# Expert up-projections: 96 + 96 rows against 128 + 64 rows, with the two 64-row rests in different halves of the array

## The chip, the cores and the metric

The kernel runs on one core of one Trainium2 chip. The metric is the device time of one execution in microseconds; before the change its median of three runs is 3272.94 us.

TensorE (PE in the profile) multiplies: it loads a stationary operand (a weight load, PEld in the profile) and then streams the columns of a moving operand past it. ScalarE is ACT, VectorE is DVE, GpSimd is POOL, and SyncE (SP) issues most of the DMAs.

## The reference, cut to what matters

The model embeds image patches, adds text tokens, runs a bidirectional selective scan over 32 sequences of 274 tokens of width 192, and then a mixture of 8 experts that sends each token to one expert. The change is in the experts alone:

```python
def _L0_ffn_ref(hidden_states, router_w, router_b, w1, w2, w3):
    route = jax.nn.softmax(hidden_states @ router_w + router_b, axis=2)
    max_prob = jnp.max(route, axis=2).reshape(-1, 1)
    max_ind = jnp.argmax(route, axis=2).reshape(-1)
    ...
        oe = jax.nn.silu(xe @ w1[e]) * (xe @ w2[e]) @ w3[e]
    ...
    out = out.astype(jnp.bfloat16) * max_prob
```

`w1[e]` and `w2[e]` are the up-projections, 192 x 512 each, and `w3[e]` is the down-projection, 512 x 192. All are float32.

## The kernel before, in words

The program has two stages. The first and by far the longest embeds the patches and runs the scan, batch by batch; all engines work in it and the change does not touch it, except that the last two weight loads of SP (lines 461 to 465) fall into its last batch.

The second stage is the mixture of experts. It sorts the 8768 tokens by expert on the chip, into `NX` = 76 tiles of 128 rows with one expert each, and then runs a loop over the tiles t that every engine unrolls in its own order; semaphores tie the engines together. Nobody plans the order: it is the order of the code in each engine's block.

- POOL gathers the 128 rows of tile t+3 from memory (`gather`, line 592) and scatters the results of tile t-2 (`scatter`, line 598).
- PE, for each t: the up-projections of tile t (lines 1019 to 1028), the transposes of the rows of tile t+2 (`transpose_x`, line 1004), the transposes of the activations of tile t-1 (line 1036), and the down-projection of tile t-2 (line 1045). The expert's number of a tile is read into a register (`expert_of`), and the weights are addressed by it.
- ACT, for each t: silu of the first up-projection (line 841), the copy of the transposed rows of tile t+2 from PSUM (`xsT_copy`, line 827), and the copy of the transposed activations of tile t-1 from PSUM (line 848).
- DVE multiplies silu by the second up-projection (line 1202) and finishes the output rows (lines 1206 and 1211).

The contraction over the width 192 doesn't fit the 128 rows of the array, so it is cut in two halves of 96 rows. A tile's rows are transposed in two blocks of 96 columns, and each of the two weights takes two matmuls of 96 rows by 512 columns, accumulated in one PSUM bank:

```python
for n, w in enumerate((w1_s, w2_s)):
    for h in range(2):
        mm = pe.matmul(up_ps[:, t % 2, n, :], xsT[t % 2][:, h, :],
                       w[:, h, bass.ds(e, 1), :].rearrange("p o h -> p (o h)"), ...)
```

A float32 matmul of the program is two passes in the trace, each with its own weight load, so these four matmuls are the 8 instructions of line 1025 that the rows show for each tile.

The weights of all experts stay in SBUF in the space of `rows_bc` (`w1_s`, `w2_s`, 96 partitions each) and `dbu_s` (`w3_s`).

Of the kernel before, what the change touches and what calls it, by code (L numbers as in the profile page):

```python
# [3 lines left out]


def early_fusion_kernel(nc: bass.Bass, patches, txt, convT, conv_bias, cls, pos, inT, dw_rows, dw_b, xpT, dtT, dt_b,
                        a_logs, d_skip, outT, router_w, router_b, w1, w2, w3, out):
    f32, bf16, u32, i32 = mybir.dt.float32, mybir.dt.bfloat16, mybir.dt.uint32, mybir.dt.int32
    ALU, ACT, AX = mybir.AluOpType, mybir.ActivationFunctionType, mybir.AxisListType

# [4 lines left out]
    D = txt.shape[2]  # L15
    DH = D // 2
# [2 lines left out]
    NS = a_logs.shape[2]  # L19
    RANK = (dtT.shape[0] - 64) if dtT.shape[0] > 64 else dtT.shape[0]  # L20
    E = router_w.shape[2]
    HID = w1.shape[3]
    HC = HID // 128
    T = B * L
    EPS = 1e-5
# [15 lines left out]
    with top:  # L41
        def sem(name):
            return top.enter_context(nc.semaphore(name))

        def sb(stack, name, shape, dt=f32):
            return stack.enter_context(nc.sbuf_tensor(name, shape, dt))

        def ps(stack, name, shape):
            return stack.enter_context(nc.psum_tensor(name, shape, f32))

        ident = sb(top, "ident", [128, 128])
# [73 lines left out]
        rows_bc = [sb(s2, f"rows_bc{k}", [128, 2, NS, L]) for k in range(2)]  # L125
# [10 lines left out]


        s3 = ExitStack()
        w1_s, w2_s = [rows_bc[k][0:DH, :, :, :].rearrange("p a n l -> p (a n l)")[:, 0:2 * E * HID]
                      .rearrange("p (a e h) -> p a e h", a=2, e=E) for k in range(2)]  # L140
        w3_s = dbu_s[:, :, :, :].rearrange("p s j t -> p (s j t)")[:, 0:HC * E * D].rearrange("p (c e d) -> p c e d", c=HC, e=E)


# [18 lines left out]
        texp_i = sb(s3, "texp_i", [1, NX], i32)  # L162
# [9 lines left out]
        NXS = 6  # L172
        NOS = 3
        xs = [sb(s3, f"xs{n}", [128, W]) for n in range(NXS)]
        xsT = [sb(s3, f"xsT{p}", [DH, 2, 128]) for p in range(2)]
        g1 = [sb(s3, f"g1_{p}", [128, HID]) for p in range(2)]
        act_s = [sb(s3, f"act_s{p}", [128, HID]) for p in range(2)]
        actT = [sb(s3, f"actT{p}", [128, HC, 128]) for p in range(2)]
# [4 lines left out]
        tr3 = ps(ps3, "tr3", [128, 2, 512])  # L183
        up_ps = ps(ps3, "up_ps", [128, 2, 2, 512])
# [9 lines left out]
        w3_in = sem("w3_in")  # L194
# [48 lines left out]
        idx_ok = sem("idx_ok")  # L243
        xs_in = [sem(f"xs_in{n}") for n in range(NXS)]
        xsT_ps = sem("xsT_ps")
        xsT_ok = sem("xsT_ok")
        up_ok = sem("up_ok")
        g1_ok = sem("g1_ok")
        act_ok = sem("act_ok")
        actT_ps = sem("actT_ps")  # L250
        actT_ok = sem("actT_ok")
# [7 lines left out]
        W3_DMAS = 3  # L259
# [80 lines left out]
        def dve_units(i, u):  # L340

            return 2 * ND * i + sum(1 for v in range(u) if not on_pool(v))

        def pool_units(i, u):

            return 2 * NP * i + sum(1 for v in range(u) if on_pool(v))
# [10 lines left out]
        def all_batches(eng, body):  # L357

            body(0, 0, 0)
            body(1, 1, 0)  # L360
            with eng.Fori(1, (B - 4) // 2) as g:
                body(2 * g, 0, g)
                body(2 * g + 1, 1, g)
            for i in range(B - 4, B):
                body(i, i % 2, i // 2)
# [3 lines left out]
        def _(sp):  # L369
# [38 lines left out]
            def store_xh(b, p):  # L408
                sp.wait_ge(ln2, LN2_OPS * b + LN2_OPS)
                for t in range(3):  # L410
                    sp.dma_start(xh_d[bass.ds(L * b + OFF[t], ROWS[t]), 0:2 * D], xh[p][0:ROWS[t], t, :]).then_inc(xh_out[p], 16)
# [46 lines left out]
                    store_bc(0, 0, before_number(0, "bc", 0) + 1)  # L458
                    load_bc(0, 0, 0)
            all_batches(sp, body)  # L460
            for k, (dst, src) in enumerate(((w1_s, w1), (w2_s, w2))):
                sp.wait_ge(dbu_ok, UN * (B - 1) + NS * k + NS)
                sp.wait_ge(hc_full, dve_units(B - 1, NS * k + NS))
                sp.wait_ge(hp_full, pool_units(B - 1, NS * k + NS))
                sp.dma_start(dst, src).then_inc(w3_in, 16)
                if k == 0:
                    store_xh(B - 2, 0)
# [154 lines left out]
        def _(act):  # L622
# [186 lines left out]
            for n, (b, (kind, j, k)) in enumerate(AFTER):  # L809
                c = number(B, 0) + n  # L810
# [16 lines left out]
            def xsT_copy(t):  # L827
                act.wait_ge(xsT_ps, t + 1)
                if t >= 2:
                    act.wait_ge(up_ok, t - 1)  # L830
                act.activation(xsT[t % 2][:, :, :], tr3[0:DH, t % 2, 0:256].rearrange("p (a b) -> p a b", a=2),
                               ACT.Copy).then_inc(xsT_ok, 1)

            xsT_copy(0)
            xsT_copy(1)
            for t in range(NX + 1):
                if t < NX:
                    act.wait_ge(up_ok, t + 1)
                    if t >= 2:
                        act.wait_ge(act_ok, t - 1)  # L840
                    act.activation(g1[t % 2][:, :], up_ps[:, t % 2, 0, :], ACT.Silu).then_inc(g1_ok, 1)  # L841
                if t + 2 < NX:
                    xsT_copy(t + 2)
                if t >= 1:
                    act.wait_ge(actT_ps, t)
                    if t >= 3:
                        act.wait_ge(dn_ok, t - 2)
                    act.activation(actT[(t - 1) % 2][:, :, :], at_ps[:, :].rearrange("p (a b) -> p a b", a=HC), ACT.Copy)\
                       .then_inc(actT_ok, 1)
# [3 lines left out]
        def _(pe):  # L853
# [126 lines left out]
            for n, (b, (kind, j, k)) in enumerate(AFTER):  # L980
                c = number(B, 0) + n
# [5 lines left out]
            for ops, out_ps in ((tri, rank_ps), (ones_b, cnt_ps)):  # L987
                for n in range(2):
                    mm = pe.matmul(out_ps[:, n, 0:NH * E], ops[:, :],
                                   chosen[:, NH * n:NH * n + NH, :].rearrange("p t e -> p (t e)"), start=True, stop=True)  # L990
                mm.then_inc(rank_ok, 1)
            for g in range(NG):
                pe.wait_ge(row_ok, 2 * g + 2)
                pe.wait_ge(tile_ok, g + 1)
                for c in range(GT):
                    mm = pe.matmul(inv_ps[:, 0:2 * NX], pick_row[g % 2][:, c, :],
                                   pick_tile[g % 2][:, c, :, :].rearrange("p a t -> p (a t)"),
                                   start=(g == 0 and c == 0), stop=(g == NG - 1 and c == GT - 1))
# [5 lines left out]
            def transpose_x(t):  # L1004
                pe.wait_ge(xs_in[t % NXS], 16 * (t // NXS) + 16)
                if t >= 2:
                    pe.wait_ge(xsT_ok, t - 1)
                for h in range(2):
                    mm = pe.transpose(tr3[0:DH, t % 2, 128 * h:128 * h + 128], xs[t % NXS][:, DH * h:DH * h + DH],
                                      ident[:, :])  # L1010
                mm.then_inc(xsT_ps, 1)

            pe.wait_ge(w3_in, 16 * W3_DMAS)
            pe.wait_ge(idx_ok, 4)
# [2 lines left out]
            for t in range(NX + 2):  # L1017
                if t < NX:
                    e = expert_of(t)
                    pe.wait_ge(xsT_ok, t + 1)  # L1020
                    if t >= 2:
                        pe.wait_ge(act_ok, t - 1)
                    for n, w in enumerate((w1_s, w2_s)):
                        for h in range(2):
                            mm = pe.matmul(up_ps[:, t % 2, n, :], xsT[t % 2][:, h, :],  # L1025
                                           w[:, h, bass.ds(e, 1), :].rearrange("p o h -> p (o h)"),
                                           start=(h == 0), stop=(h == 1))
                    mm.then_inc(up_ok, 1)
                if t + 2 < NX:
                    transpose_x(t + 2)  # L1030
                if 1 <= t <= NX:
                    pe.wait_ge(act_ok, t)
                    if t >= 2:
                        pe.wait_ge(actT_ok, t - 1)
                    for c in range(HC):
                        mm = pe.transpose(at_ps[:, 128 * c:128 * c + 128], act_s[(t - 1) % 2][:, 128 * c:128 * c + 128],  # L1036
                                          ident[:, :])
                    mm.then_inc(actT_ps, 1)
                if t >= 2:
                    e = expert_of(t - 2)  # L1040
                    pe.wait_ge(actT_ok, t - 1)
                    if t >= 3:
                        pe.wait_ge(ys_ok, t - 2)
                    for c in range(HC):
                        mm = pe.matmul(dn_ps[:, 0:D], actT[t % 2][:, c, :],  # L1045
                                       w3_s[:, c, bass.ds(e, 1), :].rearrange("p o h -> p (o h)"),
                                       start=(c == 0), stop=(c == HC - 1))
                    mm.then_inc(dn_ok, 1)
# [164 lines left out]


_INS = ["patches", "txt", "convT", "conv_bias", "cls", "pos", "inT", "dw_rows", "dw_b", "xpT", "dtT", "dt_b", "a_logs",
        "d_skip", "outT", "router_w", "router_b", "w1", "w2", "w3"]


# [62 lines left out]
```

## Time and profile before

| what | value |
|---|---|
| median of 3 runs | 3272.94 us (3269.07 to 3273.26) |
| the profiled execution | 3275.79 us |
| its span, first to last instruction | 3274.0 us |
| PE busy over the span | 3001.9 us (92%), 10860 matmul instructions |
| PE weight loads | 1864.0 us (57%) |
| DVE, ACT, POOL busy | 2757.9, 2253.9, 2762.5 us |
| last stretch, 2860 to 3260 us | PE busy 400.00 of 400 us, ACT 100.78, DVE 108.35, POOL 140.06 |

The shares over the span are those of the scan, in which four engines are busy at once. The experts' loop is the last eighth of the span, and only its own rows tell what bounds it. A matmul's record is longer than its share of the array: successive matmuls overlap, so the time that one takes from the engine is read from the start of one group to the start of the next.

### The profile page before, as it was taken

The numbers are of one execution on the slowest core, as the hardware profiler recorded it, in microseconds if no ns is written. First come the engines' busy times: TensorE is split into PE (matmuls) and PEld (weight loads), VectorE is DVE, ScalarE is ACT, GpSimd is POOL, SyncE is SP. The second block draws the span as 40 slices with busy tenths as digits, with TensorE's granted clock in tenths as the row PEclk, the third lists the DMA queues.
The fourth block names the chain that finished last, engine by engine and source line by source line (L and its number), as shares of the span: only waits on it lengthen the run. The fifth ranks groups of instructions, "written<-read, shape, count | busy, mean of one in ns | idle before, by whom it ended". The sixth has DMA issues, their size and how long they took to land.

```text
span 3274.0 us, 43108 instructions
## 1 busy us (share of the span) xinstructions
PE 3001.9 (92%) x10860; PEld 1864.0 (57%) x10860; DVE 2757.9 (84%) x2074; ACT 2253.9 (69%) x5728; POOL 2762.5 (84%) x1184
## 2 busy tenths in 40 slices
PE   6899999999999999999999999999999986399998
PEld 4555555555555565555565555555555543266665
DVE  1999999999999999999999999999999997722222
ACT  4778787787777777777777777777777765322222
POOL 3999999999999999999999999999999995433332
PEclk7999899999999999999999999999999999599999
DMA  5233333333333333333333333333333334211111
GB/s 173 104 121 130 130 130 130 130 123 125 117 126 130 130 129 130 121 114 124 118 119 127 129 130 130 130 130 127 130 122 130 122 119 126 16 54 56 55 55 44
DMA packets 72340, 375.24 MB, mean 115 GB/s; under 512 B 17738, under 2 KB 42884, under 8 KB 55492
## 3 DMA queue, kind: packets, MB, share of 16 engines
q1 hardware_dynamic: 63684, 351.30, 31.3%
q0 software_dynamic: 8512, 22.46, 2.4%
q14 instruction: 107, 0.88, 0.1%
q8 instruction: 37, 0.61, 0.1%
HBM read 343.01 MB, written 30.71 MB: 114 GB/s over the span
## 4 chain that ended last, share of the span: by engine, by line
PE 39%; DVE 33%; issue 14%; ACT 11%; POOL 2%; DVEq 1%; DMA 0%; ACTq 0%; SPq 0%; POOLq 0%
DVE da_ps L1096 21%; PE y_ps L941 10%; PE up_ps L1025 8%; PE misc L882 7%; ACT da_ps L772 6%; DVE dbu_s L1096 6%; PE y_ps L936 4%; DVE hc L1107 4%; PE dn_ps L1045 3%; PE misc L894 1%; PE misc L911 1%; POOL dbu_s L542 1%; PE y_ps L953 1%; PE at_ps L1036 1%; DVE is_tile L1181 1%
## 5 line engine op out<-in xcount | busy, mean ns | idle before, releaser
L542 POOL TENSOR_TENSOR dbu_s<-rows_bc,du 128x1644 f32<-128x1644 f32 x512 | 1726.8, 3387 | 34.9 <-POOL hp L554 27.0
L772 ACT ACTIVATE da_ps<-delta,a_neg 128x274 f32<-128x274 f32 x3072 | 1340.9, 479 | 399.3 <-DVE hc L1107 314.5
L1096 DVE TENSOR_TENSOR_SCAN da_ps<-da_ps,dbu_s 128x825 f32<-128x825 f32 x704 | 1314.0, 1866 | 63.0 <-ACT da_ps L772 62.9
L941 PE MATMUL y_ps<-hc,ident 128*128 128x512 f32 (+1 forms) x2816 | 1165.1, 544 | 66.5 <-DVE hc L1107 66.5
L941 PEld LDWEIGHTS y_ps<-hc,ident 128*128 128x128 f32 x2816 | 535.4, 200 | 561.8 <-issue 416.8
L1107 DVE TENSOR_TENSOR hc<-da_ps,rows_bc 128x822 f32<-128x822 f32 x704 | 713.9, 1014 | 75.0 <-PE y_ps L941 2.8
L1096 DVE TENSOR_TENSOR_SCAN dbu_s<-da_ps,dbu_s 128x825 f32<-128x825 f32 x320 | 597.2, 1866 | 12.8 <-ACT da_ps L772 12.8
L554 POOL TENSOR_TENSOR hp<-dbu_s,rows_bc 128x822 f32<-128x822 f32 x320 | 569.8, 1781 | 35.5 <-DVE dbu_s L1096 35.5
L936 PE MATMUL y_ps<-hp,ident 128*128 128x512 f32 (+1 forms) x1280 | 506.1, 518 | 0.0
L936 PEld LDWEIGHTS y_ps<-hp,ident 128*128 128x128 f32 x1280 | 250.4, 196 | 210.6 <-issue 167.4
L602 POOL DMA_INDIRECT out<-o_s,idx_u x76 | 75.0, 987 | 252.1 <-DVE o_s L1211 247.8
L882 PE MATMUL misc<-hx,inT 96*128 96x274 f32 x1152 | 281.6, 399 | 2.1 <-DVE diag_d L1076 1.5
L1025 PE MATMUL up_ps<-rows_bc,xsT 96*128 x608 | 277.0, 598 | 0.3 <-issue 0.3
L1202 DVE TENSOR_TENSOR act_s<-g,up_ps 128x512 f32<-128x512 f32 x76 | 52.2, 687 | 257.4 <-PE at_ps L1036 234.5
L841 ACT ACTIVATE g<-up_ps 128x512 f32<-128x512 f32 x76 | 45.5, 599 | 306.5 <-PE up_ps L1025 306.5
L882 PEld LDWEIGHTS misc<-hx,inT 96*128 96x128 f32 x1152 | 221.9, 193 | 55.3 <-issue 1.8
L911 PE MATMUL misc<-dt_in,dtT_s 48*128 48x274 f32 x384 | 151.6, 478 | 43.3 <-ACT relx L667 39.9
L1025 PEld LDWEIGHTS up_ps<-rows_bc,xsT 96*128 96x128 f32 x608 | 114.2, 192 | 111.8 <-issue 111.8
L512 POOL TENSOR_TENSOR delta<-relx,absx 128x822 f32<-128x822 f32 x64 | 123.5, 1930 | 49.9 <-ACT absx L742 49.7
L666 ACT ACTIVATE absx<-misc,dtb 128x274 f32<-128x274 f32 x192 | 91.3, 476 | 95.7 <-PE misc L911 93.5
L867 PE MATMUL misc<-convT_s,xt 128*99 128x192 f32 (+1 forms) x768 | 139.3, 332 | 8.5 <-DVE posb L1062 8.5
L867 PEld LDWEIGHTS misc<-convT_s,xt 128*99 128x99 f32 (+1 forms) x768 | 127.8, 169 | 20.0 <-DMA emb_bias<-in_conv_bias 8.4
(149 smaller groups left out, 2845.4 us busy)
## 6 DMA issues: line engine op xcount, KB each, us to landing
rows_bc<-bc_rows SPq DMA_DIRECT2D x128, 2192.0 KB, 8.8
xt<-in_patches SPq DMA_DIRECT2D x32, 591.0 KB, 3.8
h<-h_s SPq DMA_DIRECT2D x32, 222.8 KB
xh<-h SPq DMA_DIRECT2D x32, 222.8 KB
rows_bc<-in_w SPq DMA_DIRECT2D x2, 3072.0 KB, 17.1
rows<-xh SPq DMA_DIRECT2D x32, 148.5 KB
rows<-xh SPq DMA_DIRECT2D x32, 147.0 KB
rows<-xh SPq DMA_DIRECT2D x32, 115.5 KB
```

The lines of the kernel that those rows point to most:

```text
L512: gp.tensor_tensor(delta[:, k, :, :], relx[:, :, :], absx[:, :, :], ALU.add).then_inc(delta_ok, 1)
L542: gp.tensor_tensor(dbu_s[:, s:s + 2, :, 1:LP], b_all[k][:, n:n + 2, :].unsqueeze(2).to_broadcast([128, 2, J, L]), du[:, k, :, :].unsqueeze ...
L554: gp.tensor_tensor(hp[:, m % RINGP, :].rearrange("p (j t) -> p j t", j=J), dbu_s[:, u % SLOTS, :, 1:LP], c_all[k][:, n:n + 1, :].to_broadc ...
L772: e = act.activation(da_ps[:, u % 2, LP * j + 1:LP * j + LP], delta[:, k, j, :], ACT.Exp, scale=a_neg[:, J * k + j, n:n + 1])
L867: mm = pe.matmul(m[0:ROWS[j], 0:D], xt[:, c, OFF[j]:OFF[j] + ROWS[j]], convT_s[:, c, :], start=(c == 0), stop=False)
L882: mm = pe.matmul(m[:, 0:L], inT3[:, h, w, 128 * j:128 * j + 128], hx[p][:, h, w:w + L], start=(h == 0 and w == 0), stop=(h == 1 and w == 2))
L911: mm = pe.matmul(m[:, 0:L], dtT_s[r, 128 * j:128 * j + 128], dt_in[r, :], start=True, stop=True)
L936: mm = pe.matmul(y_ps[:, a:b], ident[:, :], hp[:, pool_units(0, u) % RINGP, a:b], start=False, stop=last)
L941: mm = pe.matmul(y_ps[:, a:b], ident[:, :], hc[:, (dve_units(0, u) + 2 * ND * p) % RING, a:b], start=False, stop=last)
L1025: mm = pe.matmul(up_ps[:, t % 2, n, :], xsT[t % 2][:, h, :], w[:, h, bass.ds(e, 1), :].rearrange("p o h -> p (o h)"), start=(h == 0), stop ...
L1096: dve.tensor_tensor_scan(o, a, b, 0.0, ALU.mult, ALU.add).then_inc(scan_ok, 1)
L1107: dve.tensor_tensor(hc[:, (m + 2 * ND * p) % RING, :].rearrange("p (j t) -> p j t", j=J), h, c_all[k][:, n:n + 1, :].to_broadcast([128, J, ...
```

## The change

Both up-projections are cut as 128 + 64 rows instead of 96 + 96. The first weight keeps its first 128 rows as the head, the second its last 128 rows, so that the 64-row rests are at opposite ends: those of `w1` lie in partitions 64 to 127, those of `w2` in partitions 0 to 63 of one array `w_rest`. The rows of a tile are transposed in two overlapping blocks of 128 columns (0 to 127 and 64 to 191), which serve the heads as a whole and the rests by their halves.

A tile's up-projections are now two matmuls of 128 rows by 512 columns and four of 64 rows by 256 columns. The four alternate between the lower and the upper half of the array's rows. ACT copies the expert's rests into a tile of their own, `rest`, two tiles ahead. SP loads 4096 KB and 2048 KB of weights where it loaded 3072 KB twice.

```diff
-        w1_s, w2_s = [rows_bc[k][0:DH, :, :, :].rearrange("p a n l -> p (a n l)")[:, 0:2 * E * HID]
-                      .rearrange("p (a e h) -> p a e h", a=2, e=E) for k in range(2)]
+        wh_s, wr_s = [rows_bc[k][:, :, :, :].rearrange("p a n l -> p (a n l)") for k in range(2)]
+        wh_s = wh_s[:, 0:2 * E * HID].rearrange("p (a e h) -> p a e h", a=2, e=E)
+        wr_s = wr_s[:, 0:E * HID].rearrange("p (e h) -> p e h", e=E)
...
-        xsT = [sb(s3, f"xsT{p}", [DH, 2, 128]) for p in range(2)]
+        xsT = [sb(s3, f"xsT{p}", [128, 2, 128]) for p in range(2)]
+        rest = [sb(s3, f"rest{p}", [128, HID]) for p in range(2)]
...
-            for k, (dst, src) in enumerate(((w1_s, w1), (w2_s, w2))):
+            for k, (dst, src) in enumerate(((wh_s, w_head), (wr_s, w_rest))):
...
+            def rest_copy(t):
+
+                e = act.value_load(texp_i[0:1, t:t + 1], min_val=0, max_val=E - 1)
+                if t >= 2:
+                    act.wait_ge(up_ok, t - 1)
+                act.activation(rest[t % 2][:, :], wr_s[:, bass.ds(e, 1), :].rearrange("p o h -> p (o h)"), ACT.Copy)\
+                   .then_inc(rest_ok, 1)
+
+            act.wait_ge(w3_in, 16 * W3_DMAS)
+            act.wait_ge(idx_ok, 4)
+            rest_copy(0)
+            rest_copy(1)
             xsT_copy(0)
             xsT_copy(1)
...
                 if t + 2 < NX:
                     xsT_copy(t + 2)
+                    rest_copy(t + 2)
...
-                for h in range(2):
-                    mm = pe.transpose(tr3[0:DH, t % 2, 128 * h:128 * h + 128], xs[t % NXS][:, DH * h:DH * h + DH],
-                                      ident[:, :])
-                mm.then_inc(xsT_ps, 1)
+                pe.transpose(tr3[:, t % 2, 0:128], xs[t % NXS][:, 0:128], ident[:, :])
+                pe.transpose(tr3[:, t % 2, 128:256], xs[t % NXS][:, DR:D], ident[:, :]).then_inc(xsT_ps, 1)
...
-                    for n, w in enumerate((w1_s, w2_s)):
-                        for h in range(2):
-                            mm = pe.matmul(up_ps[:, t % 2, n, :], xsT[t % 2][:, h, :],
-                                           w[:, h, bass.ds(e, 1), :].rearrange("p o h -> p (o h)"),
-                                           start=(h == 0), stop=(h == 1))
+                    for n in range(2):
+                        pe.matmul(up_ps[:, t % 2, n, :], xsT[t % 2][:, n, :],
+                                  wh_s[:, n, bass.ds(e, 1), :].rearrange("p o h -> p (o h)"), start=True, stop=False)
+                    pe.wait_ge(rest_ok, t + 1)
+                    for c in range(2):
+                        for n in range(2):
+                            r, q = slice(DR - DR * n, 2 * DR - DR * n), slice(HID // 2 * c, HID // 2 * c + HID // 2)
+                            mm = pe.matmul(up_ps[:, t % 2, n, q], xsT[t % 2][r, 1 - n, :],
+                                           rest[t % 2][r, q], start=False, stop=(c == 1))
                     mm.then_inc(up_ok, 1)
```

`DR` is 64. The two rests write different PSUM banks (`n` picks the bank) and read different partitions.

On PE, one tile's up-projections in the middle of the loop, before (`tr` is the transposes of the rows, `at_ps` those of the activations):

```order
L1025 ISA [waits act_ok,xsT_ok]
L1025 MATMUL up_ps<-rows_bc,xsT 128x512
L1025 ISA
L1025 MATMUL up_ps<-rows_bc,xsT 128x512
L1025 REGISTER_ALU
L1025 MATMUL up_ps<-rows_bc,xsT 128x512
L1025 REGISTER_ALU
L1025 MATMUL up_ps<-rows_bc,xsT 128x512
L1009 MATMUL tr<-ident,xs 96x128 [waits xsT_ok,xs_in0]
L1009 MATMUL tr<-ident,xs 96x128
```

And of the change:

```order
L1039 ISA [waits act_ok,xsT_ok]
L1039 MATMUL up_ps<-rows_bc,xsT 128x512
L1039 ISA
L1039 MATMUL up_ps<-rows_bc,xsT 128x512
L1045 MATMUL up_ps<-rest,xsT 128x256 [waits rest_ok]
L1045 MATMUL up_ps<-rest,xsT 128x256 x3
L1025 MATMUL tr<-ident,xs 128x128 [waits xsT_ok,xs_in3]
L1026 MATMUL tr<-ident,xs 128x128
```

Two of the four matmuls of 512 columns have become four of 256 columns out of `rest`, with one more wait ahead of them; what follows on PE is in the same order as before.

On ACT, two tiles in the middle of the loop, before (`g_0`, `g_1` are the silu tiles):

```order
L841 ACTIVATE g_1<-up_ps 128x512 [waits act_ok,up_ok]
L831 ACTIVATE xsT<-tr 96x256 [waits up_ok,xsT_ps]
L848 ACTIVATE actT<-at_ps 128x512 [waits dn_ok,actT_ps]
L841 ACTIVATE g_0<-up_ps 128x512 [waits act_ok,up_ok]
L831 ACTIVATE xsT<-tr 96x256 [waits up_ok,xsT_ps]
L848 ACTIVATE actT<-at_ps 128x512 [waits dn_ok,actT_ps]
```

And of the change, where a tile has a register load and the copy of the rests between the other two copies:

```order
L857 ACTIVATE g_1<-up_ps 128x512 [waits act_ok,up_ok]
L835 ACTIVATE xsT<-tr 128x256 [waits up_ok,xsT_ps]
L840 TENSOR_LOAD texp_i
L840 ISA x2
L843 ISA [waits up_ok]
L843 ACTIVATE rest<-rows_bc 128x512
L865 ACTIVATE actT<-at_ps 128x512 [waits dn_ok,actT_ps]
L857 ACTIVATE g_0<-up_ps 128x512 [waits act_ok,up_ok]
```

The copy of the transposed activations stands behind one more copy of 128 x 512 elements on its engine.

## Rows read from the trace of the kernel before

**Rows 1.** Windows: length; busy PE, PEld, DVE, ACT, POOL; clock, DMA share, GB/s
```profile
2840.00:2860.00 20.00, 12.93 (x30) 5.78 (x31) 4.09 (x15) 2.91 (x5) 5.89 (x6) 0.59 0.22 60
2860.00:3260.00 400.00, 400.00 (x1635) 253.19 (x1633) 108.35 (x222) 100.78 (x223) 140.06 (x143) 1.00 0.18 53
```
**Rows 2.** Chain of waits from 2860 us on: shares by engine and line
```profile
by line: PE up_ps L1025 61.5%; PE dn_ps L1045 23.3%; PE at_ps L1036 7.9%; PE tr L1009 3.9%; DMA out<-o_s,idx_u 1.1%; issue 0.4%; POOL out L602 0.2%; DVE o_s L1211 0.1%; DVE ys L1206 0.1%; POOLq L618 0.0%; POOLq L601 0.0%
```
**Rows 3.** Timeline of PE, one tile: start, duration, line, operation, count
```profile
3049.61 3.60 PE L1025 MATMUL up_ps<-rows_bc,xsT 96*128 x8
3053.05 0.38 PE L1009 MATMUL tr<-ident,xs 128*96 128x128 f32 x2
3053.27 0.60 PE L1036 MATMUL at_ps<-ident,act_s 128*128 128x128 f32 x4
3053.70 1.47 PE L1045 MATMUL dn_ps<-dbu_s,actT 128*128 x8
3055.01 1.45 PE L1025 MATMUL up_ps<-rows_bc,xsT 96*128 x3
```
**Rows 4.** Timeline of PE in the scan, around two matmuls of 48 rows
```profile
119.50 1.54 PE L941 MATMUL y_ps<-hc,ident 128*128 128x512 f32 x4
120.98 0.73 PE L911 MATMUL misc<-dt_in,dtT_s 48*128 48x274 f32 x2
121.64 1.19 PE L898 MATMUL misc<-hx,inT_z 96*128 96x274 f32 x4
122.76 0.73 PE L911 MATMUL misc<-dt_in,dtT_s 48*128 48x274 f32 x2
123.41 3.03 PE L941 MATMUL y_ps<-hc,ident 128*128 128x512 f32 x8
126.28 0.59 PE L936 MATMUL y_ps<-hp,ident 128*128 128x512 f32 x1
...
127.66 1.09 PE L898 MATMUL misc<-hx,inT_z 96*128 96x274 f32 x4
128.59 0.59 PE L941 MATMUL y_ps<-hc,ident 128*128 128x512 f32 x1
```
**Rows 5.** Timeline of PE's weight loads: one stretch of a tile, one in the scan
```profile
3053.16 0.47 PEld L1036 LDWEIGHTS at_ps<-ident,act_s 128*128 128x128 f32 x4
3053.60 1.28 PEld L1045 LDWEIGHTS dn_ps<-dbu_s,actT 128*128 128x128 f32 x8
...
120.98 0.29 PEld L911 LDWEIGHTS misc<-dt_in,dtT_s 48*128 48x128 f32 x2 [0.42 <-issue]
```
**Rows 6.** Timeline of PE ahead of the loop, at the lower clock: bf16, then f32
```profile
2840.42 1.17 PE L996 MATMUL dn_ps<-pick_tile,pick_row 128*128 128x152 bf16 x8 [0.99 <-DVE pick_tile L1184]
2849.54 7.12 PE L1025 MATMUL up_ps<-rows_bc,xsT 96*128 x8 [0.30 <-issue]
```
**Rows 7.** A group by line from 2780 us on: busy us, mean ns, idle before
```profile
L996 PE MATMUL dn_ps<-pick_tile,pick_row 128*128 128x152 bf16 x96 | 14.1, 326 | 43.5 <-DVE pick_tile L1184 28.5 <-ACT pick_row L825 15.0
```
**Rows 8.** Timeline of ACT: the first copy of the loop, then one tile
```profile
2848.13 0.38 ACT L831 ACTIVATE xsT<-tr 96x256 f32<-96x256 f32 x1 [9.71 <-PE tr L1009]
...
3053.25 0.60 ACT L841 ACTIVATE g<-up_ps 128x512 f32<-128x512 f32 x1 [4.04 <-PE up_ps L1025]
3053.74 0.37 ACT L831 ACTIVATE xsT<-tr 96x256 f32<-96x256 f32 x1
3054.01 0.59 ACT L848 ACTIVATE actT<-at_ps 128x512 f32<-128x512 f32 x1
```
**Rows 9.** Timeline of POOL: the scatter of one tile, with the idle time before it
```profile
3050.91 0.99 POOL L602 DMA_INDIRECT out<-o_s,idx_u  x1 [3.13 <-DVE o_s L1211]
```
**Rows 10.** DMA issues: count, KB each, median us to landing; then SP's timeline
```profile
xs<-rows,idx_u POOLq DMA_INDIRECT x76, 3.1
rows_bc<-in_w SPq DMA_DIRECT2D x2, 3072.0 KB, 17.1
...
2717.28 0.33 SPq L465 DMA_DIRECT2D rows_bc<-in_w  x1
```

More of the change, by code:

```diff
@@ L6, in early_fusion_kernel @@
 def early_fusion_kernel(nc: bass.Bass, patches, txt, convT, conv_bias, cls, pos, inT, dw_rows, dw_b, xpT, dtT, dt_b,
-                        a_logs, d_skip, outT, router_w, router_b, w1, w2, w3, out):
+                        a_logs, d_skip, outT, router_w, router_b, w_head, w_rest, w3, out):
     f32, bf16, u32, i32 = mybir.dt.float32, mybir.dt.bfloat16, mybir.dt.uint32, mybir.dt.int32
@@ L21, in early_fusion_kernel @@
     E = router_w.shape[2]
-    HID = w1.shape[3]
+    HID = w_rest.shape[2]
+    DR = D - 128
     HC = HID // 128
@@ L248, in early_fusion_kernel @@
         g1_ok = sem("g1_ok")
+        rest_ok = sem("rest_ok")
         act_ok = sem("act_ok")
@@ L830, in xsT_copy @@
                     act.wait_ge(up_ok, t - 1)
-                act.activation(xsT[t % 2][:, :, :], tr3[0:DH, t % 2, 0:256].rearrange("p (a b) -> p a b", a=2),
+                act.activation(xsT[t % 2][:, :, :], tr3[:, t % 2, 0:256].rearrange("p (a b) -> p a b", a=2),
                                ACT.Copy).then_inc(xsT_ok, 1)
+            def rest_copy(t):
[8 more added lines that the diff above has]
+            rest_copy(1)
             xsT_copy(0)
@@ L1215 @@
 _INS = ["patches", "txt", "convT", "conv_bias", "cls", "pos", "inT", "dw_rows", "dw_b", "xpT", "dtT", "dt_b", "a_logs",
-        "d_skip", "outT", "router_w", "router_b", "w1", "w2", "w3"]
+        "d_skip", "outT", "router_w", "router_b", "w_head", "w_rest", "w3"]
 def kernel(x, txt, L0_tok_conv_w, L0_tok_conv_b, L0_tok_cls_token, L0_tok_pos_emb, L0_attn_in_proj_w, L0_attn_conv_w,
@@ L1265 @@
         "router_b": np.broadcast_to(np.asarray(L0_ffn_router_b), (128, E)),
-        "w1": np.asarray(L0_ffn_w1).reshape(E, 2, DH, HID).transpose(2, 1, 0, 3),
-        "w2": np.asarray(L0_ffn_w2).reshape(E, 2, DH, HID).transpose(2, 1, 0, 3),
+        "w_head": np.stack([np.asarray(L0_ffn_w1)[:, :128], np.asarray(L0_ffn_w2)[:, D - 128:]]).transpose(2, 0, 1, 3),
+        "w_rest": np.concatenate([np.asarray(L0_ffn_w2)[:, :D - 128], np.asarray(L0_ffn_w1)[:, 128:]], axis=1).transpose(1, 0, 2),
         "w3": np.asarray(L0_ffn_w3).reshape(E, HID // 128, 128, D).transpose(2, 1, 0, 3),
```

## The prediction, made before the changed kernel ran

> **What bounds the kernel now.** I read four views. [...] Then the chain of waits from 2860 us on: nearly all of it is PE's own, 61.5% the up-projections of line 1025 [rows 2]. So whatever TensorE saves or loses per tile comes out in the end, 76 times.
>
> Third, one tile on PE's timeline. Up-projections start at 3049.61 and the transposes after them at 3053.05: 3.44 us for 8 passes, 0.43 each. Transposes of rows 0.22, of activations 0.43, down-projection 1.31; the next tile starts at 3055.01, so a period is 5.40 us [rows 3]. Time goes with columns: 0.43/512 = 0.84 ns a column, and the transposes' four passes of 128 columns in 0.43 us give the same 0.84 [rows 3]. A pass of 256 columns is thus 0.215 us where it runs by itself.
>
> Fourth, the places of the scan where the array changes its shape, since the change adds such places. A matmul of 48 rows (line 911) stands between matmuls of 96 and 128 rows. By columns the four passes of line 941 (2 x 512 + 2 x 310) should take 1.38; they take 1.48 up to line 911. Four passes of line 898 take 0.93 where 128-row work follows, 1.12 where line 911 does. The two passes of line 911 should be 0.465 and take 0.66 and 0.65. The eight passes of line 941 behind them should be 2.76 and take 2.87 [rows 4]. Together 0.10 + 0.195 + 0.19 + 0.185 + 0.11 = 0.78 us for four changes: **0.195 us for each change between a small and a full array**. Between 96 and 128 rows (line 898 to line 941) there is none.
>
> **The change, part by part.**
>
> *Removed:* four of eight passes of 512 columns, 4 x 0.43 = 1.72 us a tile. The four passes of 128 rows that stay cost what 96 rows cost (lines 941 and 898, same ns a column) [rows 4].
>
> *Added, the shape changes:* into the 64-row matmuls and out of them, 2 x 0.195 = 0.39 us a tile. The bounds: 0, if the scan's gaps come from its waits rather than from the shape, and 0.39. I take 0.39, since four of four such places show it.
>
> *Added, the eight passes of 256 columns.* In program order (each float32 matmul is two passes): lower half of the weights' rests, two passes; other half, two passes; then again. No row shows two halves of the array at work at once, so this is bounded from both sides. From above: none overlap, 8 x 0.215 = 1.72, and if each of the three changes of half cost as much as a change of shape, 2.31. From below: all four pairs side by side, 0.86. Passes of the same half must follow each other, so if passes start in order the second pass of one matmul can only run beside the first of the next. That makes five slots: 5 x 0.215 = 1.08. I take 1.08, because every resource that two passes would share shows room in rows. PSUM and the moving stream take bf16 passes of 152 columns in (1.17 - 0.33)/7 = 0.12 us, 0.79 ns a column at the lower clock [rows 6, 7], where a float32 pass of 512 columns takes up to 7.12/8 = 0.89 us, 1.7 ns a column [rows 6]: a float32 pass uses half of what they take. Weight loads follow each other every 0.11 us (four in 0.44) [rows 5], and a slot of 0.215 needs two. The second load of line 911 ends 0.29 us after the first began [rows 5], so loads run at that rate in the small shape too. The two rests write different banks.
>
> [...]
>
> [...]
>
> *Moved or added on ACT:* a register load and a copy of 128 x 512 for each tile. A copy of that size takes 0.59 [rows 8]. ACT's tile is then 0.60 + 0.37 + 0.59 + 0.59 = 2.15 us, of a period of 5.15. What is queued behind it is the copy of the transposed activations, which ends at 3054.60 [rows 8] and is read by the next tile's down-projection, 3053.70 + 5.40 = 3059.10 [rows 3]: 4.5 us of slack, of which the copy takes 0.6 and the load some part. PE's new wait on the rests has all of PE behind it, but the rests are copied two tiles ahead; it costs nothing unless the register load is over about 3 us (5.15 - 2.15). At the loop's start two copies go ahead of ACT's first copy, which starts after 9.71 us of idling [rows 8]; the gather hides them.
>
> *Others.* POOL idles 3.13 us before each scatter [rows 9], and 0.25 us less of period leaves that; a gather lands in 3.1 us [rows 10], and the transposes that read it are a period later. SP's first weight load has a third more bytes: 17.1 us becomes some 23, from 2717 [rows 10], against a first use at 2849 [rows 6]. No cost.
>
> *Sum per tile:* 1.72 + 0.39 + 1.08 = 3.19 against 3.44: 0.25 us less, times 76 = 19 us. The profiled execution took 3275.79 (span 3274.0), so 3256.8 by it; it lies 2.85 us above the median, and by the median of 3272.94 the forecast is **3254**.
>
> **The rivals.**
>
> *One load ahead.* PE may load only one set of weights ahead whichever half they are for, as it does in the loop now, where loads and matmuls alternate one by one. The first pass of the other half then starts 0.11 us after the pass that it should run beside, and only half of each overlap is left: five slots and three times 0.107, 1.40. Sum 3.51, +0.07 a tile, +5 us: 3278. Against it: a load for a half that stands idle has room in the array.
>
> *The halves don't overlap (the change doesn't do what it says).* Eight passes one by one: 1.72 + 0.39 + 1.72 = 3.83, +0.39 a tile, +30 us: 3303. This is the slower case. It decides from the point where the eight passes take over 3.44 - 1.72 - 0.39 = 1.33 us, 0.166 from one start to the next. For it: no float32 pass in the trace runs beside another. With a change of shape's price at each change of half too, +0.98 a tile, +74 us: 3347.
>
> *Shape changes are cheaper.* At half the price the gain is 0.44 a tile, 33 us: 3240; at none, 0.64, 49 us: 3224. For it: the loads of line 911 carry waits for other engines. Against it: the gap is the same in four places.
>
> *ACT late.* Register loads over 3 us would make ACT the bound; each us more than that is 76 us. Nothing speaks for it but that the rows show no such load on ACT.
>
> **How the numbers follow.** Forecast 0.54, with its own range 3244 to 3266; one load ahead 0.16; no overlap 0.15, its dearer form 0.04; cheaper shape changes 0.07; ACT late 0.04. About 0.2% (6.5 us) is what a measurement can tell from no change. Faster: 0.51 of the forecast's and the cheaper case's 0.07, 0.58. The same: one load ahead, less its upper part, 0.11, and 0.03 of the forecast's, 0.14. Slower: 0.05 + 0.19 + 0.04 = 0.28. The range for 8 in 10 takes in one load ahead and the half-priced shape change, and leaves out the two cases without overlap and ACT late: 3236 to 3284.
>
> **What would show it.** Right: a period of 5.15 us on PE, 3.19 from the first up-projection to the transposes; gaps of about 0.2 us ahead of the first 64-row pass and behind the last; starts of 256-column passes in pairs a few ns apart, 1.08 us for all eight; PE still busy throughout and ACT's new copy at 0.6. Wrong: starts evenly 0.215 apart (no overlap); starts alternating 0.215 and 0.11 (one load ahead); more than 0.2 us at each change of half; PE idle on ACT's rests; clock under 1.00 in the loop.

## The result, and the profile after

The changed kernel takes 3233.43 us, median of four runs (3231.35 to 3236.84), beside 3273.1 us of the kernel before: a ratio of 0.988, 95% interval 0.9866 to 0.9893, 39.7 us less. The forecast was 3254, range 3236 to 3284: the sign was right, the gain twice as large as said, and the time lies below the range.

| | before | after |
|---|---|---|
| profiled execution, us | 3275.79 | 3235.09 |
| its span, us | 3274.0 | 3233.3 |
| one tile's period, us | 5.40 | 4.88 |
| from the up-projections' start to the transposes, us | 3.44 | 2.87 |

The windows of the loop (columns as in [rows 1]) and its chain of waits by line, after:

```profile
2860.00:3220.00 360.00, 359.79 (x1920) 241.49 (x1917) 108.33 (x222) 145.89 (x293) 140.07 (x143) 1.00 0.21 59
```

```profile
by line: PE up_ps L1039 33.5%; PE dn_ps L1064 25.8%; PE up_ps L1045 21.0%; PE at_ps L1055 8.7%; PE tr L1025 5.0%; PE tr L1026 2.1%; DMA out<-o_s,idx_u 1.2%; issue 0.5%; POOL out L606 0.3%; DVE o_s L1230 0.1%; DVE ys L1225 0.1%; POOLq L622 0
```

PE is still busy throughout (359.79 of 360 us), at clock 1.00, and the chain is still its own; the up-projections' share went from 61.5% [rows 2] to 33.5 + 21.0. ACT has 0.41 busy us for each us of the loop instead of 0.25.

One tile on PE's timeline (start us, duration us, line and operation, count), to be laid beside [rows 3]:

```profile
2989.56 1.88 PE L1039 MATMUL up_ps<-rows_bc,xsT 128*128 x4
2991.37 1.14 PE L1045 MATMUL up_ps<-rest,xsT 64*128 64x256 f32 x8
2992.43 0.33 PE L1025 MATMUL tr<-ident,xs 128*128 128x128 f32 x1
2992.59 0.27 PE L1026 MATMUL tr<-ident,xs 128*128 128x128 f32 x1
2992.70 0.60 PE L1055 MATMUL at_ps<-ident,act_s 128*128 128x128 f32 x4
2993.14 1.47 PE L1064 MATMUL dn_ps<-dbu_s,actT 128*128 x8
2994.44 1.88 PE L1039 MATMUL up_ps<-rows_bc,xsT 128*128 x4
```

Read from start to start: the heads take 1.81 (four passes of 0.43 and 0.09), the eight passes of the rests 1.06, both transposes 0.27 (0.22 before), the rest as before; 2989.56 to 2994.44 is 4.88.

What is called a pass here is one matmul record of the trace. Counted over all 76 tiles (records, then weight loads), the up-projections before:

```profile
L1025 PE MATMUL up_ps<-rows_bc,xsT 96*128 x608 | 277.0, 598 | 0.3 <-issue 0.3
L1025 PEld LDWEIGHTS up_ps<-rows_bc,xsT 96*128 96x128 f32 x608 | 114.2, 192 | 111.8 <-issue 111.8
```

And after, the heads, the rests and the transposes of the activations:

```profile
L1039 PE MATMUL up_ps<-rows_bc,xsT 128*128 x304 | 144.7, 599 | 0.3 <-issue 0.3
L1039 PEld LDWEIGHTS up_ps<-rows_bc,xsT 128*128 128x128 f32 x304 | 56.0, 192 | 37.6 <-issue 37.6
L1045 PE MATMUL up_ps<-rest,xsT 64*128 64x256 f32 x608 | 87.0, 405 | 0.0
L1045 PEld LDWEIGHTS up_ps<-rest,xsT 64*128 64x128 f32 x608 | 52.8, 187 | 61.9 <-issue 56.9 <-ACT rest L843 1.5
L1055 PE MATMUL at_ps<-ident,act_s 128*128 128x128 f32 x304 | 45.7, 273 | 0.0
L1055 PEld LDWEIGHTS at_ps<-ident,act_s 128*128 128x128 f32 x304 | 35.5, 141 | 0.7 <-issue 0.7
```

The program has 4 x 76 = 304 matmuls in line 1025, and 608 records with 608 loads stand for them; 152 heads have 304 and 304, 304 rests 608 and 608. So each of these float32 matmuls is two passes, each with its own load. The transposes of the activations, float32 as well, have one of each: 304 in the program, 304 records, 304 loads.

The 1.06 us are too little for five slots of 0.215 with a weight load ahead of them. Where they go is seen by cutting the timeline short. First PE's matmuls up to 2991.40, then its weight loads up to 2991.40, then those up to 2991.50:

```profile
2991.37 0.49 PE L1045 MATMUL up_ps<-rest,xsT 64*128 64x256 f32 x2
```

```profile
2991.36 0.19 PEld L1045 LDWEIGHTS up_ps<-rest,xsT 64*128 64x128 f32 x2 [0.76 <-issue]
...
2991.36 0.30 PEld L1045 LDWEIGHTS up_ps<-rest,xsT 64*128 64x128 f32 x4 [0.76 <-issue]
```

Two loads fit into the 0.19 us of a single one, and four into 0.30, where two took 0.29 in the small shape before [rows 5]. Two matmuls have begun by 2991.40 (one by 2991.37, both by 2991.375), and both are over after 0.49 us together, where the two of line 911 in one half took 0.73 [rows 4]; `e3_same_half` below shows the same cuts with both rests in one half. So the halves load and multiply side by side from their first pass on. Eight passes are then four slots: 0.11 for the first load, 4 x 0.215 = 0.86, and 0.09 until the first load of full-array work: 1.06.

What is new on ACT, one tile:

```profile
2992.55 0.60 ACT L857 ACTIVATE g<-up_ps 128x512 f32<-128x512 f32 x1 [2.77 <-PE up_ps L1045]
2993.04 0.38 ACT L835 ACTIVATE xsT<-tr 128x256 f32<-128x256 f32 x1
2993.55 0.63 ACT L843 ACTIVATE rest<-rows_bc 128x512 f32 x1
2994.09 0.58 ACT L865 ACTIVATE actT<-at_ps 128x512 f32<-128x512 f32 x1
```

The copy takes 0.63. The register load ahead of it mostly hides behind the other copies: what shows of it is 0.13 us, from the end of the copy of the rows (2993.42) to the start of the new one (2993.55). ACT still idles 2.77 us a tile on PE (4.04 before [rows 8]).

### The profile page after: what moved, and what is told of

It is laid out like the page before. It is cut to its first block, busy times and chain, and to the rows that moved or that the text cites. A ratio compares the mean times of both kernels' runs of the same rounds, so it can differ in the third digit from the quotient of the medians.

```text
span 3233.3 us, 43945 instructions
## 1 busy us (share of the span) xinstructions
PE 2959.5 (92%) x11164; PEld 1851.9 (57%) x11164; DVE 2757.9 (85%) x2074; ACT 2302.6 (71%) x5804; POOL 2762.6 (85%) x1184
## 4 chain that ended last, share of the span: by engine, by line
PE 37%; DVE 33%; issue 14%; ACT 12%; POOL 2%; DVEq 1%; DMA 0%; ACTq 0%; SPq 0%; POOLq 0%
DVE da_ps L1115 21%; PE y_ps L958 10%; PE misc L899 7%; ACT da_ps L776 6%; DVE dbu_s L1115 6%; PE up_ps L1039 4%; DVE hc L1126 4%; PE y_ps L953 4%; PE dn_ps L1064 3%; PE up_ps L1045 3%; POOL dbu_s L546 1%; PE misc L911 1%; PE misc L928 1%; PE y_ps L970 1%; PE at_ps L1055 1%
## 5 line engine op out<-in xcount | busy, mean ns | idle before, releaser
L1039 PE MATMUL up_ps<-rows_bc,xsT 128*128 x304 | 144.7, 599 | 0.3 <-issue 0.3
L928 PEld LDWEIGHTS misc<-dt_in,dtT_s 48*128 48x128 f32 x384 | 61.0, 199 | 134.1 <-issue 59.5
## 6 DMA issues: line engine op xcount, KB each, us to landing
rows_bc<-in_w_head SPq DMA_DIRECT2D x1, 4096.0 KB, 12.1
```

The lines of the kernel that those rows point to most:

```text
L928: mm = pe.matmul(m[:, 0:L], dtT_s[r, 128 * j:128 * j + 128], dt_in[r, :], start=True, stop=True)
L1039: pe.matmul(up_ps[:, t % 2, n, :], xsT[t % 2][:, n, :], wh_s[:, n, bass.ds(e, 1), :].rearrange("p o h -> p (o h)"), start=True, stop=False)
```

## The experiments

All six were timed beside the kernel before on the same chip; the kernel before had medians of 3272.71 (first four) and 3274.53 us (last two) there.

**Pieces of one half first** (`e1_apart`). Only the order of issue changes:

```diff
-                    for c in range(2):
-                        for n in range(2):
+                    for n in range(2):
+                        for c in range(2):
```

> The same eight passes of 256 columns, but both pieces of one half first and then both of the other. Theory A (each half of the array takes its own passes as soon as it is free, whatever stands between them in the program): nothing changes against the changed kernel, a period of 4.89 us and 3233 us. Theory B (a matmul can start beside the one just before it, and no earlier): only the second piece of the first half and the first of the second half run together, six slots of 0.215 us where there were four, +0.43 us a tile, 3266 us. My forecast's rule (single passes start in the program's order): seven slots, +0.65 a tile, 3282 us.

Measured: 3234.09 us, ratio 0.987 (0.9853 to 0.9886). PE's timeline of the rests, then its matmuls and its weight loads up to 3000.68:

```profile
3000.61 1.14 PE L1045 MATMUL up_ps<-rest,xsT 64*128 64x256 f32 x8
3001.68 0.33 PE L1025 MATMUL tr<-ident,xs 128*128 128x128 f32 x1
```

```profile
3000.61 0.49 PE L1045 MATMUL up_ps<-rest,xsT 64*128 64x256 f32 x2
...
3000.61 0.20 PEld L1045 LDWEIGHTS up_ps<-rest,xsT 64*128 64x128 f32 x2 [0.76 <-issue]
```

Again two loads in little more than the time of one, and 1.07 us for all eight passes. Two passes of one half can't be what starts together here (`e3_same_half`), so the first pass of the second half starts with the first pass of the first, while the three that stand between them in the program have yet to start. Theory A holds; theory B (six slots) and the forecast's rule (seven) are out by 0.43 and 0.65 us a tile.

**Rests in pieces of 512 columns** (`e2_whole`):

```diff
-                    for c in range(2):
-                        for n in range(2):
-                            r, q = slice(DR - DR * n, 2 * DR - DR * n), slice(HID // 2 * c, HID // 2 * c + HID // 2)
-                            mm = pe.matmul(up_ps[:, t % 2, n, q], xsT[t % 2][r, 1 - n, :],
-                                           rest[t % 2][r, q], start=False, stop=(c == 1))
+                    for n in range(2):
+                        r = slice(DR - DR * n, 2 * DR - DR * n)
+                        mm = pe.matmul(up_ps[:, t % 2, n, :], xsT[t % 2][r, 1 - n, :], rest[t % 2][r, :],
+                                       start=False, stop=True)
```

> The rests as two matmuls of 512 columns, one for each half, instead of four of 256. Theory A and theory B: both passes of the one run beside both of the other, 2 x 0.43 = 0.86 us as now, 3233 us. My forecast's rule (passes start in order): three slots of 0.43, 1.29 us, +0.43 a tile, 3266 us; that is also what the pieces of 256 columns would be there for.

Measured: 3235.26 us, ratio 0.9876 (0.9859 to 0.9892). PE's timeline:

```profile
3002.17 1.13 PE L1044 MATMUL up_ps<-rest,xsT 64*128 64x512 f32 x4
3003.23 0.33 PE L1025 MATMUL tr<-ident,xs 128*128 128x128 f32 x1
```

1.06 us, as with the small pieces. Cutting the rests into 256 columns and issuing them in turn gives nothing; what the change gains, two matmuls in two halves give as well. Four passes more in the same 1.06 us also show no fixed price of a pass.

**Both rests in the same half** (`e3_same_half`):

```diff
-                            r, q = slice(DR - DR * n, 2 * DR - DR * n), slice(HID // 2 * c, HID // 2 * c + HID // 2)
+                            r, q = slice(DR, 2 * DR), slice(HID // 2 * c, HID // 2 * c + HID // 2)
```

> Both rests in the upper half of the array (the second weight's rest is then multiplied by other rows of the tile, so the output differs); everything else as in the changed kernel. If the gain is the overlap of the halves, the eight passes take 1.72 us instead of 0.86, +0.86 a tile, 65 us: 3299 us, 26 us slower than before. If it comes from anything else (half as many rows in use, smaller pieces), it stays near 3233.

Measured: 3298.97 us, ratio 1.0072 (1.0055 to 1.0089), slower than before. PE's timeline, then its matmuls and its weight loads up to 3001.10:

```profile
3001.03 1.99 PE L1045 MATMUL up_ps<-rest,xsT 64*128 64x256 f32 x8
3002.95 0.33 PE L1025 MATMUL tr<-ident,xs 128*128 128x128 f32 x1
```

```profile
3001.03 0.48 PE L1045 MATMUL up_ps<-rest,xsT 64*128 64x256 f32 x1
...
3001.03 0.18 PEld L1045 LDWEIGHTS up_ps<-rest,xsT 64*128 64x128 f32 x1 [0.76 <-issue]
```

1.92 us instead of 1.06: eight passes one behind the other, 8 x 0.215 = 1.72, and the same 0.20. Only one load and one matmul have begun 0.07 us in, where the changed kernel has two of each after 0.04. The overlap of the halves is 0.86 us a tile, and without it the change loses. This is the forecast's rival without overlap (3303), 4 us off.

**Two visits to the halves** (`e4_two_visits`), heads and rests by halves of the columns:

```diff
+                    for c in range(2):
+                        q = slice(HID // 2 * c, HID // 2 * c + HID // 2)
+                        for n in range(2):
+                            pe.matmul(up_ps[:, t % 2, n, q], xsT[t % 2][:, n, :],
+                                      wh_s[:, n, bass.ds(e, 1), q].rearrange("p o h -> p (o h)"), start=True, stop=False)
+                        for n in range(2):
+                            r = slice(DR - DR * n, 2 * DR - DR * n)
+                            mm = pe.matmul(up_ps[:, t % 2, n, q], xsT[t % 2][r, 1 - n, :],
+                                           rest[t % 2][r, q], start=False, stop=True)
```

> Heads and rests by halves of the columns: heads of 256 columns, their rests, heads of the other 256, their rests. The same columns in all, but four changes of the array's shape for each tile instead of two, and the two new ones have no wait for another engine. If a change of shape costs the 0.195 us of the forecast: +0.39 us a tile, 30 us, 3263 us. If the gaps at such places come from the waits of other engines: 3233 us.

Measured: 3267.42 us, ratio 0.998 (0.997 to 0.999). PE's timeline:

```profile
3000.16 1.03 PE L1042 MATMUL up_ps<-rows_bc,xsT 128*128 x4
3001.12 0.70 PE L1046 MATMUL up_ps<-rest,xsT 64*128 64x256 f32 x4
3001.75 1.13 PE L1042 MATMUL up_ps<-rows_bc,xsT 128*128 x4
3002.81 0.70 PE L1046 MATMUL up_ps<-rest,xsT 64*128 64x256 f32 x4
3003.45 0.33 PE L1025 MATMUL tr<-ident,xs 128*128 128x128 f32 x1
...
3005.46 1.03 PE L1042 MATMUL up_ps<-rows_bc,xsT 128*128 x4
```

The period is 5.30, 0.41 more than the changed kernel's 4.88 to 4.89, for two changes of shape more: 0.20 each, with no wait for another engine there. The second heads take 1.06 from start to start, their four passes 0.86; the second rests 0.64, their two slots 0.43. The price that the forecast took from the scan is the price of the shape.

**The rests of two tiles in one visit** (`e6_two_tiles`). An even tile also does the rests of the next one, which start its sums; `rests` is the two matmuls of `e2_whole` behind their wait:

```diff
+                    def rests(u, first):
+                        pe.wait_ge(rest_ok, u + 1)
+                        for n in range(2):
+                            r = slice(DR - DR * n, 2 * DR - DR * n)
+                            mm = pe.matmul(up_ps[:, u % 2, n, :], xsT[u % 2][r, 1 - n, :], rest[u % 2][r, :],
+                                           start=first, stop=not first)
+                        return mm
+
+                    for n in range(2):
+                        mm = pe.matmul(up_ps[:, t % 2, n, :], xsT[t % 2][:, n, :],
+                                       wh_s[:, n, bass.ds(e, 1), :].rearrange("p o h -> p (o h)"),
+                                       start=(t % 2 == 0), stop=(t % 2 == 1))
+                    if t % 2 == 0:
+                        rests(t, False).then_inc(up_ok, 1)
+                        pe.wait_ge(xsT_ok, t + 2)
+                        if t >= 1:
+                            pe.wait_ge(act_ok, t)
+                        rests(t + 1, True)
+                    else:
+                        mm.then_inc(up_ok, 1)
```

> The rests of two tiles side by side in the program: an even tile does its heads, its rests and the rests of the next tile (which start that tile's sums); the odd tile then adds only its heads. One visit to the halves for two tiles, rests as pieces of 512 columns. A visit costs what e4_two_visits and the changed kernel show at its two ends, 0.09 + 0.107 going in and 0.09 + 0.06 coming out, 0.35 us; half of it saved is 0.175 us a tile, 13 us: 3220 us against 3233. Rival: PE now has to wait for the free PSUM banks of the next tile half a period earlier, and stands idle there; then nothing is gained, or it is slower than 3233.

Measured: 3221.6 us, ratio 0.9842 (0.9828 to 0.9855), 52.9 us less than before and, by intervals that don't meet, faster than the changed kernel. PE's timeline over two tiles:

```profile
2999.84 1.88 PE L1047 MATMUL up_ps<-rows_bc,xsT 128*128 x4
3001.65 1.99 PE L1042 MATMUL up_ps<-rest,xsT 64*128 64x512 f32 x8
3003.57 0.33 PE L1025 MATMUL tr<-ident,xs 128*128 128x128 f32 x1
...
3005.58 1.88 PE L1047 MATMUL up_ps<-rows_bc,xsT 128*128 x4
3007.30 0.27 PE L1025 MATMUL tr<-ident,xs 128*128 128x128 f32 x1
...
3009.25 1.88 PE L1047 MATMUL up_ps<-rows_bc,xsT 128*128 x4
```

Two tiles take 9.41 us (2999.84 to 3009.25), 4.71 each, 0.17 less than the changed kernel, as expected. The odd tile's heads pass into the transposes without a gap, 1.72. PE's earlier wait for the banks shows nowhere from 2860 to 3220 us.

**Without ACT's copy** (`e5_one_expert`), the rests of the first expert read in place for every tile. Against `e2_whole` the matmuls change as below; the copies and register loads on ACT and PE's wait for them are left out too:

```diff
-                        mm = pe.matmul(up_ps[:, t % 2, n, :], xsT[t % 2][r, 1 - n, :], rest[t % 2][r, :],
+                        mm = pe.matmul(up_ps[:, t % 2, n, :], xsT[t % 2][r, 1 - n, :], wr_s[r, 0, :],
```

> ACT's copy of the rests and its register load left out: the rests are read in place, and those of the first expert for every tile, so the output differs; pieces of 512 columns as in e2_whole. If the copy is hidden, as the forecast had it, 3234 us as e2_whole; if ACT's later copy of the activations, or PE's wait on the rests, holds anything up, or the loop's start does, it is faster by that: 0.1 us a tile would be 8 us.

Measured: 3231.72 us, ratio 0.9881 (0.9864 to 0.9898), beside 0.9876 of `e2_whole`. PE's timeline of one tile:

```profile
3003.98 1.88 PE L1026 MATMUL up_ps<-rows_bc,xsT 128*128 x4
3005.79 1.13 PE L1030 MATMUL up_ps<-rows_bc,xsT 64*128 64x512 f32 x4
...
3008.87 1.45 PE L1026 MATMUL up_ps<-rows_bc,xsT 128*128 x3
```

The period is 4.89, as with the copies: they and the register loads on ACT cost nothing in the loop. Nor do they at its start: from the last write of the row numbers (`idx_u`) to the first up-projection it is 6.06 us here (2837.33 to 2843.39) and 5.99 in `e2_whole` (2843.52 to 2849.51).

## Why the prediction was wrong, point by point

*The bound* was right: PE had no idle time before (400.00 busy us of 400 [rows 1]) and has almost none after (359.79 of 360), so each saving per tile came out 76 times.

*The heads* were right: four passes of 128 rows in 1.72.

*The changes of shape* were priced at 0.195 each, 0.39 a tile. `e4_two_visits` measured 0.20 between the halves and ordinary full-array work. In the changed kernel a tile pays 0.34: 0.09 and a load of 0.11 going in, 0.09 and 0.05 coming out, where two transposes follow and take only 0.05 more (0.27 instead of 0.22). The term was 0.05 too large.

*The five slots* are the step that failed: "if passes start in order the second pass of one matmul can only run beside the first of the next". No run shows five slots, nor the order of starts that they rest on: that order was the author's assumption. What the runs show is four slots. In `e1_apart` a first pass of the second half starts with the first pass of the first, past the three that the program puts between: by 3000.68, 0.07 us after the first start, two passes have begun, and the second is one that stands behind four in the program. All eight took 1.07 us in that order of issue and 1.06 in the changed kernel's, as if each half took its passes as it got free. So the slots are 0.86 us, which the prediction named as the lower bound and passed over, and the term was 0.22 too large. The argument from shared resources was half right: PSUM and the moving stream did have room for two passes (eight in 1.06 us, against 1.92 in one half). But it counted weight loads as one stream, two in a slot of 0.215, and they run side by side too (two in 0.19).

The slots alone would have made the forecast 3237, just inside its range; the way out of the small shape took it past the lower end. Both terms together: 1.72 + 0.34 + 0.86 = 2.92 against 3.19, 0.27 us a tile, 76 times 20.5: the 19 us of the forecast become 39.5, where the medians moved by 39.7. That the two agree so closely is luck. The period itself fell from 5.394 to 4.888 us (medians, from one tile's first transpose of activations to the next one's), which is 38.5 for 76 tiles, and the rest of the difference isn't all the change's. Of the profiled execution's 40.7 us, 1.4 lie ahead of the loop: the last write of the row numbers came at 2842.12 instead of 2843.56. That stage is untouched, and in the experiments' profiles the write lies anywhere from 2837.3 to 2845.1. From the first up-projection to the first transposes of activations, partly at the lower clock (granted clock 0.70 over that stretch, 0.68 before), it is 1.9 less (2848.17 to 2857.14, before 2849.54 to 2860.37), and from there to the last tile's 37.5 less (to 3218.85, before to 3259.56).

*ACT, POOL, the DMAs* cost nothing, as said. `e5_one_expert` shows it for ACT. POOL still idles 2.63 us before a scatter (2990.85), and PE waits for no transfer from 2860 to 3220 us. One reading was off without a price: the larger weight load of 4096 KB landed after 12.1 us, not some 23.

*The rivals.* One load ahead and ACT late did not occur: two loads took 0.19 us, and ACT idled 2.77 us a tile. No overlap is what `e3_same_half` makes of the kernel, at the price worked out. The chances were at fault in one place: the range's lower end, 3236, rested on cheaper changes of shape alone, and the case of four slots, which the bounds held (0.86), had no chance of its own.

## What to carry to other kernels

Where a contraction leaves a rest of half the array or less, try the rests of two products in different halves and different PSUM banks: here, with rests of 64 rows, float32 passes then overlapped fully (eight of 256 columns in 1.06 us, against 1.92 in one half), in both orders of issue and in pieces of 256 and of 512 columns. Both halves in one bank, and rests smaller than 64 rows, were not tried. Each visit cost 0.34 to 0.40 us for going in and out of the small shape, so gather the rests of several tiles into one visit (`e6_two_tiles` did it for two), and compare that price with the overlapped time (here 0.86 us) before splitting. A bound worked out from rows and passed over for a rule that no row shows should keep a chance of its own.

## What the runs showed of the hardware that was not expected

Here matmuls in different halves of the array's rows started together even when others of the first half stood between them in the program (two begun within 0.07 us in `e1_apart`, one in `e3_same_half`), and their weight loads ran side by side: two in 0.19 us, where the two of line 911, in one half, took 0.29 [rows 5]. A change between the small and the full shape cost, worked out from the starts, 0.09 us from the end of the streaming to the next weight load (the last head pass starts at 2990.84, and 0.43 later, at 2991.27, its columns are through; the load starts at 2991.36), and then that load in the open: 0.11, which with the 0.09 makes the 0.20 of `e4_two_visits`, and 0.05 where transposes follow (0.27 for the two instead of 0.22).
